# Reordering one cross-attention stage: keys two chunks ahead instead of three, and weights, variance and square sums moved within the streams of three engines

## What was changed

On TensorE, two key chunks of the next group instead of three are computed in `change`, and within `step` the chunk computed is c + 2 instead of c + 3; the variance of chunk 0 moves from `change` to `step`, behind the first weighing. On VectorE, the running maximum and the shift come ahead of the variance read of the next chunk; the fold of chunk 0 and that of chunk 1 move behind the row maximum and the first two shifts in `change`, the variance read of chunk 0 moves to the start of `step`, and the key weights of the next group are copied after the last chunk instead of after the one before it, without their wait for the last keys. On ScalarE, the square of chunk 1 of the next group is split around the first exponential.

```diff
--- before.py
+++ after.py
@@ -2056,7 +2056,7 @@
                     pe.wait_ge(sem("x2_wk_ready"), g + 1)
                     if not (isinstance(g, int) and g == 0):
                         pe.wait_ge(sem("x2_squared"), g * NC)
-                elif c >= 3:
+                if c >= 3:
                     pe.wait_ge(sem("x2_squared"), g * NC + (c - 2))
                 for k in range(KT):
                     ins = pe.matmul(ps[:, c % 3, 0:width(c)], x2_wk[:, k, :], ctxT[:, k, span(c)],
@@ -2143,11 +2143,10 @@
 
                 if ahead is not None:
                     keys(ahead, 0)
-                    keys(ahead, 1)
                 if scored is not None:
                     turn_top(scored)
                 if ahead is not None:
-                    keys(ahead, 2)
+                    keys(ahead, 1)
                 if scored is not None:
                     spread_top(scored)
                 else:
@@ -2155,7 +2154,6 @@
                 if weighed is not None:
                     turn_mix(weighed)
                 if ahead is not None:
-                    variance(ahead, 0)
                     scores(ahead, 0)
                 if scored is None:
                     project(2, 4)
@@ -2168,8 +2166,10 @@
                     if weighed is not None:
                         weigh(weighed, c)
                     if scored is not None:
-                        if c + 3 < NC:
-                            keys(scored, c + 3)
+                        if c == 0:
+                            variance(scored, 0)
+                        if c + 2 < NC:
+                            keys(scored, c + 2)
                         if c + 1 < NC:
                             variance(scored, c + 1)
                             scores(scored, c + 1)
@@ -2186,7 +2186,6 @@
             pe.wait_ge(sem("ctxT_in"), 16)
             keys(0, 0)
             keys(0, 1)
-            keys(0, 2)
 
             for c in range(2):
                 ins = pe.matmul(bank(3 + c), V("head_ln")[:, 7:8].broadcast_to([128, 128]), x2_raw[:, 1536 + 512 * c:2048 + 512 * c],
@@ -2202,9 +2201,8 @@
                                 start=True, stop=True)
             ins.then_inc(sem("x2_core_out_psum"), 1)
             pe.wait_ge(sem("x2_const_ready"), since("x2_const_ready", 1))
+            scores(0, 0)
             pe.wait_ge(sem("x2_mean_ready"), since("x2_mean_ready", 1))
-            variance(0, 0)
-            scores(0, 0)
             step(0, None, 1)
             pe.wait_ge(sem("ctxN_in"), 16)
             step(1, 0, 2)
@@ -2261,9 +2259,7 @@
             link(dve, "dve", dve.tensor_scalar(x2_queries, x2_raw[:, 1536:2560], V("head_ln")[:, 6:7], None, ALU.mult))
             wks, wvs = cut(W("x2_kx"), KT, 1024), cut(W("x2_vx"), KT, 1024)
 
-            def key_weights(g, before=None):
-                if before is not None:
-                    dve.wait_ge(sem("x2_keys_psum"), before * NC + NC)
+            def key_weights(g):
                 dve.tensor_copy(x2_wk, wks[:, :, ds(g * GD, GD)]).then_inc(sem("x2_wk_ready"), 1)
 
             def tile(g):
@@ -2354,7 +2350,6 @@
                 if ahead is not None:
                     dve.wait_ge(sem("x2_scores_psum"), since("x2_scores_psum", scored * NC + NC))
                     tile(ahead)
-                    fold(ahead, 0)
                 if scored is not None:
                     top_of_rows(scored)
                 if weighed is not None:
@@ -2363,29 +2358,31 @@
                     keep_top(scored)
                     shift(scored, 0)
                 if ahead is not None:
-                    read_var(ahead, 0)
-                    fold(ahead, 1)
+                    fold(ahead, 0)
                 if scored is not None:
                     shift(scored, 1)
+                if ahead is not None:
+                    fold(ahead, 1)
 
             def step(scored, weighed, ahead):
                 for c in range(NC):
+                    if scored is not None and c == 0:
+                        read_var(scored, 0)
                     if weighed is not None and c == 0:
                         shift(weighed, 2)
                     if scored is not None:
                         scale(scored, c, weighed)
-                    if scored is not None and c + 1 < NC:
-                        read_var(scored, c + 1)
-                    if scored is not None:
                         running_max(scored, c)
                     if weighed is not None and c >= 1 and c + 2 < NC:
                         shift(weighed, c + 2)
+                    if scored is not None and c + 1 < NC:
+                        read_var(scored, c + 1)
                     if scored is not None and c + 2 < NC:
                         fold(scored, c + 2)
                     if c == 1 and weighed is not None and scored is not None:
                         value_weights(weighed)
-                    if c == NC - 2 and ahead is not None:
-                        key_weights(ahead, scored)
+                    if c == NC - 1 and ahead is not None:
+                        key_weights(ahead)
                 change(scored, weighed, ahead)
 
             key_weights(0)
@@ -2403,7 +2400,6 @@
             dve.wait_ge(sem("x2_const_ready"), since("x2_const_ready", 1))
             tile(0)
             fold(0, 0)
-            read_var(0, 0)
             fold(0, 1)
             weights_here(dve, "x2_vx")
 
@@ -2523,11 +2519,14 @@
                     copy_keys(ahead, 0)
                     square(ahead, 0)
                     copy_keys(ahead, 1)
-                    square(ahead, 1)
                 if weighed is not None:
                     copy_mix(weighed)
+                if ahead is not None:
+                    square_lower(ahead, 1)
                 if scored is not None:
                     exp(scored, 0)
+                if ahead is not None:
+                    square_upper(ahead, 1)
                 if weighed is not None:
                     copy_cross(weighed)
                 if scored is not None:
```

## The computation

```python
# qx: [1, 64, 8 groups, 2 heads, 128], normalised; cond: the context [1, 6272, 256]
kvx = jnp.einsum('bsi,oi->bso', cond, w_kv_x)
kx, vx = jnp.split(kvx, 2, axis=-1)
kx = _ln(kx.reshape(b, sc, g, d), kxln_w, kxln_b)      # layer norm over 128 features of each group
vx = vx.reshape(b, sc, g, d)
xout = _gqa(qx, kx, vx).reshape(b, s, nh * d)          # softmax(qx kx / sqrt(128)) vx, per group
```

## The kernel as it stood

| what | value |
|---|---|
| median of 3 runs | 1290.52 us |
| lowest to highest | 1287.4 to 1291.61 us |
| the profiled execution, its own time | 1287.4 us |
| its span from the first to the last instruction | 1285.3 us |
| mean granted TensorE clock | 0.974 |
| TensorE matmul busy | 1185.3 us (92%) |
| VectorE busy | 887.2 us (69%) |
| ScalarE busy | 489.8 us (38%) |
| GpSimd busy | 155.5 us (12%) |

### Its profile

One profiled execution on the slowest core, in us unless ns is written; L12 is line 12 of the kernel. 1 busy time (PEld: TensorE's weight loads), 2 busy tenths in 40 slices (PEclk: granted clock), 3 DMA queues, 4 the chain that ended last, 5 costly groups with the idle time before them and its releaser, 6 DMA issues.

```text
span 1285.3 us, 22002 instructions
## 1 busy us (share of the span) xinstructions
PE 1185.3 (92%) x7487; PEld 738.6 (57%) x7504; DVE 887.2 (69%) x2329; ACT 489.8 (38%) x1024; POOL 155.5 (12%) x146
## 2 busy tenths in 40 slices
PE   8999999998789997889989999999999999898898
PEld 4666666665334454443656666767676767654354
DVE  3666666668868887442697888888888888824344
ACT  2333323332137778013344454545444545201113
POOL 0000000002000000100042322222222223000000
PEclk9999999999999998899799999999999999899999
DMA  6100001002200000795000000000000000131440
GB/s 238 33 16 18 31 16 32 17 4 79 90 26 2 1 1 1 302 327 197 1 1 1 1 1 1 0 0 0 0 0 0 0 1 1 66 115 33 162 190 4
DMA packets 17943, 64.51 MB, mean 50 GB/s; under 512 B 1376, under 2 KB 8288, under 8 KB 14432
## 3 DMA queue, kind: packets, MB, share of 16 engines
q1 hardware_dynamic: 17456, 63.08, 13.7%
q10 hardware_dynamic: 432, 0.72, 0.2%
HBM read 63.72 MB, written 0.07 MB: 50 GB/s over the span
## 4 chain that ended last, share of the span: by engine, by line
PE 74%; DVE 14%; issue 6%; ACT 3%; POOL 2%; DMA 1%; DVEq 0%; SPq 0%; POOLq 0%; ACTq 0%
PE ps L2099 11%; PE ps L2062 10%; PE ps L1467 10%; PE ps L1755 7%; PE ps L2089 5%; PE ps L1477 4%; PE ps L1431 4%; PE ps L1454 3%; PE ps L1764 2%; POOL x_sum L2576 1%; PE ps L2022 1%; PE ps L1437 1%; DVE S L2301 1%; DVE wide L1604 1%; PE ps L2137 1%
## 5 line engine op out<-in xcount | busy, mean ns | idle before, releaser
L2062 PE MATMUL ps<-keysT,row_biases_sb 128*128 128x512 f32 (+1 forms) x416 | 187.9, 579 | 10.4 <-DVE row_biases_sb L2267 10.4
L2099 PE MATMUL ps<-vals,S 128*128 128x257 f32 x784 | 188.0, 383 | 0.8 <-ACT S L2509 0.8
L2576 POOL TENSOR_TENSOR x_sum<-x_max,consts 128x4 f32<-128x4 f32 (+1 forms) x104 | 133.3, 1282 | 398.3 <-DVE x_max L2289 398.3
L2099 PEld LDWEIGHTS ps<-vals,S 128*128 128x128 f32 x784 | 143.4, 192 | 18.3 <-issue 0.9
L1467 PE MATMUL ps<-ring,S 128*128 128x512 f32 (+1 forms) x392 | 134.6, 486 | 1.2 <-DVEq L1533 1.2
L2509 ACT ACTIVATE S<-S 128x512 f32<-128x512 f32 (+1 forms) x104 | 62.6, 605 | 171.5 <-DVE S L2336 170.7
L2301 DVE SCALAR_TENSOR_TENSOR S<-ps,x_sum,keysT 128x128 f32<-128x128 f32 x392 | 110.9, 344 | 18.0 <-PE ps L2099 10.4
L2062 PEld LDWEIGHTS ps<-keysT,row_biases_sb 128*128 128x128 f32 x416 | 77.1, 193 | 71.6 <-issue 63.8
L2089 PE MATMUL ps<-x_q,x_keys 128*128 128x128 f32 x784 | 115.1, 289 | 0.0
L1518 ACT ACTIVATE S<-ps 128x512 f32<-128x512 f32 x98 | 53.2, 595 | 154.8 <-PE ps L1477 154.8
L1755 PE MATMUL ps<-keysT,vals 128*128 (+2 forms) x208 | 106.2, 599 | 4.2 <-DVE vals L1835 2.9
(11 more groups left out here) (452 smaller groups left out, 1688.8 us busy)
## 6 DMA issues: line engine op xcount, KB each, us to landing
ring<-weights SPq DMA_DIRECT2D x24, 1024.0 KB, 5.0
keysT<-ctxT SPq DMA_DIRECT2D x1, 6272.0 KB, 20.1
vals<-ctxN SPq DMA_DIRECT2D x1, 6272.0 KB, 23.8
S<-ctxT SPq DMA_DIRECT2D x12, 512.0 KB, 4.1
keysT<-weights SPq DMA_DIRECT2D x6, 864.0 KB, 8.7
ring<-weights SPq DMA_DIRECT2D x6, 768.0 KB, 5.2
ring<-weights SPq DMA_DIRECT2D x2, 864.0 KB, 5.4
row_biases_sb<-row_biases SPq DMA_DIRECT2D x1, 1416.0 KB, 12.1
```

What stands on the lines that cost most here:

```text
L2062: ins = pe.matmul(ps[:, c % 3, 0:width(c)], x2_wk[:, k, :], ctxT[:, k, span(c)], start=k == 0, stop=k == KT - 1)
L2099: ins = pe.matmul(bank(6, D + 1), S[:, a:a + TILE], ctx_and_ones[:, SUB * c + s, :], start=c == 0 and s == 0, stop=c == NC - 1 and s == su ...
L2576: pool.tensor_tensor(x2_inv[:, c % 2, 0:n], x2_var[:, c % 2, 0:n], C("neg_half").broadcast_to([128, n]), ALU.pow)\
```

## Forecast, written ahead of the run

TensorE was taken to bound the stage, with the change judged at the boundary between groups: 2.0 us more idling less about 0.5 regained, net about +1.4, seven times +10 us, giving 1300 us, range 1286 to 1311.

## On the chip

Run time went up by 1.4%.

The changed kernel takes 1309.07 us (median of four, 1303.74 to 1312.90) against 1291.07 us before (1287.40 to 1291.79): a ratio of 1.0138, 95% interval 1.0100 to 1.0176, or 18 us slower. The time lies in the predicted range of 1286 to 1311 us and on the predicted side, but the loss is nearly twice the +10 us of the sum.

The account below looks back on a forecast made before the run.

Parts of the forecast that it names:

- the +10 us of the sum: Seven boundaries with a next group: net about +1.4 us at each, together +10 us.
- Where the time goes is between two groups: TensorE bounds the body, where other engines' savings are worth 0.7 us at most; the change must be judged at the boundary.
- The longer wait: At the boundary, next keys begin near 800.2 instead of 798.22, after VectorE's later weight copy: TensorE idles 2.0 us longer.
- The sum at full clock: Per boundary: 2.0 us more idling, about 0.5 us of idle between transposes regained, moved chunk paid in body; net about +1.4.
- No change of clock: Between groups, unstated: the clock was not mentioned; first keys to first weighing was reckoned at 6.5 us instead of 8.4.
- The strongest way to end faster: At the boundary, if VectorE's chain of the maximum sets the first weighing: 1 us less each, 1283 us; chance of faster 0.20.
- The danger that keys one chunk later leave folds late: In every chunk, keys computed one chunk later leave fold and variance late, costing more than counted; no size given.

## Afterwards

### Why the prediction was right in direction and too small in size

**The main cause.** The change made the kernel 18 us slower (1309.07 against 1291.07 us), and about 12 of these are TensorE's clock. The next group's key weights are copied after the last chunk's scaling, and at the boundary between two groups TensorE idles some 3.5 us for them. In that wait, at six of seven boundaries, the granted clock falls from 1.00 to 0.50 (2.4 to 1.2 GHz), and the next keys run at half speed. With ten useless matmuls in the wait and nothing else altered the clock stayed at 1.00 at these six, and the ratio to the kernel before fell from 1.0138 to 1.0044. The other 6 us are the longer wait, less what the rest of the change gives back: with the copy made early again and the rest of the wait filled as well, the ratio was 0.9997. One profiled execution of each kernel says the same. From the stage's first keys to the first weighing behind its last boundary it took 424.4 us before, 444.8 in the changed kernel, 431.0 with the wait filled, and 424.3 with the early copy and the wait filled.

**Where the time goes is between two groups: right.** In the body TensorE was busy 47.84 of 48.50 us before and 49.84 of 49.90 after.

**The longer wait: right.** The forecast put the first keys 2.0 us later, since GpSimd's inverse starts later and VectorE scales the last chunk and takes its maximum before it copies the weights. The wait went from 1.46 to 3.54 us, 2.08 more.

**The sum at full clock: right in kind, a little high.** It said +1.4 us per boundary, from 2.0 of wait less 0.5 of idling (which is 1.5). With the wait filled by useless matmuls, a steady group took 61.15 us against 60.26, +0.9. The terms: +2.08 of wait; the moved key chunk and variance, 2.1 us of TensorE work, leave the boundary and are paid in the body; about 0.5 us of idling around the transposes is gone, as forecast; and 0.66 us in the body, which TensorE had spent waiting for the fold of the last full chunk, is gone too. That the last term should shrink "a little" was said, but it was not counted. It stands in the trace of the kernel before as the idle time ahead of the variance:

```profile
792.99 0.25 PE L2073 MATMUL ps<-sw_value_part,wide 128*128 128x1 bf16 x4 [0.66 <-DVE wide L2279]
```

**No change of clock: wrong, and this is the step that failed.** The forecast didn't name the clock, and its sum took every matmul at the length that it had before. The row that bore on it was at hand: the kernel had its clock at 1.00 over the steady boundaries with 1.46 us of idling, and the forecast more than doubled this gap without asking what the clock would do. From first keys to first weighing the forecast said 6.5 us, which takes the moved chunk out of 8.4 but not the 0.5 of idling; it was 5.80 at full clock (with ten useless matmuls in the wait), and 7.24 or 8.41 in turn in the changed kernel. These 1.4 and 2.6 us make 12 us over six boundaries, as much as the ratios of the times say. That 1309 us lies in the range all the same is the range's width: its upper end lay 11 us above the forecast, and nothing in it allowed for the clock.

The Trainium skill bears on it. Its page "TensorE: Matmul & The Clock Gate", Part 1, says that "the default state is throttled, and activity releases the throttle", and its section on HAM oscillation (HAM is its name for the block that sets TensorE's clock by TensorE's activity) describes a loop that waits in every iteration and so starts every iteration slow. The trace of the changed kernel agrees on both: each of six boundaries has its own fall and recovery, with 0.52 granted from 812 to 816 us and 1.00 from 816 on. But a wait in every iteration wasn't enough in every kernel here: with the late copy as the only change it was 2.74 us long, and five iterations in a row began at 1.00.

**The strongest way to end faster: didn't happen.** It needed VectorE's chain of the maximum to set the first weighing. In the kernel before, the first exponential, which ends this chain, was done at 806.37, and TensorE came from one matmul straight to the next until it weighed at 806.61: its queue set the time. After the change TensorE has less to do there and waits 0.21 us for the exponential.

**The danger that keys one chunk later leave folds late: didn't happen.** The late copy and late variance read put into the kernel before, with keys three chunks ahead, cost 32 us (ratio 1.0252), more than the whole change. The fall of the clock costs about as much there (2.0 to 2.2 us at a steady boundary) as in the changed kernel (1.4 and 2.6 in turn). What the changed kernel saves against that one lies in TensorE's other waits, about 1.6 us in each group; among them are the 0.5 us at the transposes and the 0.66 us for the fold. Keys two chunks ahead and the other moves give this together; none of them was measured alone.

**What stays open.** Why the clock falls after one wait and not after another. With the weights copied early again it fell at six boundaries with 1.8 to 1.95 us of idling; with the late copy as the only change to the kernel before it held at five boundaries through 2.74 us, and at the one ahead of them fell after 2.65. So the same kernel, with nearly the same wait, did both. This points to the moment at which the wait comes, which isn't shown: no run moved a wait of fixed length in time.

### What to carry to other kernels

When a change lengthens an idle gap of TensorE, price two things: the gap, and the matmuls behind it at half clock; here each came to about 2 us per boundary. Part of the first was given back elsewhere, and the second was missing from the forecast. Read the granted clock of the stretch behind each repeated gap, after as well as before: more busy time for the same number of matmuls is the sign. To tell the clock's share from the wait's, fill the gap with matmuls that nobody reads; if the time falls, the clock was the cost, and a control on the kernel whose clock is full should show nothing.

### What the runs showed of the hardware that was not expected

- In the changed kernel the clock fell 1.9 to 3.1 us after TensorE's last matmul (idle from 806.98, at 0.50 from 808.99) and came back after 3 or 5 us of work in turn.
- It can also fall when TensorE is back at work: with the weights copied early again it fell 0.2 to 1.1 us after the next keys had begun (keys from 802.39, at 0.50 from 802.74).
- Idle time alone doesn't order the cases: 1.8 to 1.95 us lost the clock at six boundaries of one kernel; in another, 2.74 us kept it at five and 2.65 us lost it at one.
- The slow stretch alternated in place in the changed kernel: the steady boundaries took 7.24 and 8.41 us in turn. The executions of this kernel spread from 1303 to 1316 us, with mean clocks of 0.966 to 0.953; whether the alternation makes this spread isn't shown, as the kernel with its wait filled spread from 1288 to 1299 us.
- Ten matmuls of 512 bf16 columns that nobody reads (nine in the trace, 2.11 us) held the clock over a wait of 3.54 us.
